# Two mixtures of experts: the products that build the slot map get operands of type fp32r, and the gate is carried in two columns

## The edit

`lane_hot` and `told` move out of `core.rows` (fp32) into the weight tiles `w2h` and `w2l`, which are declared fp32r; `tile_hot` stays in `core.rows`, one row up. So the map products have fp32r operands. As one fp32r number holds less of a gate than fp32 does, the gate goes in as a rounded part and the remainder: `told` has 23 columns more, and one zero column that makes the number even (70 instead of 46). Two small fp32r tiles hold the parts, and `gate_of` is the sum of two columns of the result. The constant table grows by 24 columns.

```diff
-                  ("minus_lane", P), ("token", T), ("spare", 2 * ST)):
+                  ("minus_lane", P), ("token", T), ("spare", 3 * ST + 1)):
...
-        lane_hot = core.rows[:, 0:4, :].rearrange("p a (b n) -> p (a b) n", n=P)
-        tile_hot = core.rows[:, 5, 0:2 * T * ST].rearrange("p (i m) -> p i m", m=ST)
-        told = core.rows[:, 6:8, :].rearrange("p a d -> p (a d)")[:, 0:2 * T * 2 * ST].rearrange("p (i c) -> p i c", c=2 * ST)
+        lane_hot = w2h[:, 0:4, :].rearrange("p a (b n) -> p (a b) n", n=P)
+        tile_hot = core.rows[:, 4, 0:2 * T * ST].rearrange("p (i m) -> p i m", m=ST)
+        TOLD = 3 * ST + 1
+        told = w2l[:, 0:3, :].rearrange("p a d -> p (a d)")[:, 0:2 * T * TOLD].rearrange("p (i c) -> p i c", c=TOLD)
+        gate_part = [sb(f"gate_part{n}", [P, T, 2], F32R) for n in range(2)]
...
                 dve.tensor_scalar(core.gate[:], core.gate[:], scale, None, ALU.mult)
+                dve.drain()
+            else:
+                dve.drain()
+            dve.tensor_copy(gate_part[0][:], core.gate[:])
+            dve.tensor_scalar(told[:, :, 3 * ST:TOLD], core.gate[:].rearrange("p t k -> p (t k)").unsqueeze(2), 0.0, None, ALU.mult)
+            dve.drain()
+            dve.tensor_tensor(gate_part[1][:], core.gate[:], gate_part[0][:].bitcast(F32), ALU.subtract)
             dve.wait_ge(counted, 1)
...
-            dve.tensor_tensor(told[:, :, ST:2 * ST].rearrange("p (k t) m -> p k t m", k=2),
-                              tile_hot.rearrange("p (k t) m -> p k t m", k=2),
-                              core.gate[:].rearrange("p t k -> p k t").unsqueeze(3).to_broadcast([P, 2, T, ST]), ALU.mult)
+            for c, part in enumerate(gate_part):
+                dve.tensor_tensor(told[:, :, ST * (c + 1):ST * (c + 2)].rearrange("p (k t) m -> p k t m", k=2),
+                                  tile_hot.rearrange("p (k t) m -> p k t m", k=2),
+                                  part[:].bitcast(F32).rearrange("p t k -> p k t").unsqueeze(3).to_broadcast([P, 2, T, ST]), ALU.mult)
...
-            dve.tensor_copy(core.gate_of[:], RP[:, 1, ST:2 * ST]).then_inc(gates_known, 1)
+            dve.tensor_copy(core.gate_of[:], RP[:, 1, ST:2 * ST])
+            dve.drain()
+            dve.tensor_tensor(core.gate_of[:], core.gate_of[:], RP[:, 1, 2 * ST:3 * ST], ALU.add).then_inc(gates_known, 1)
...
-            pe.matmul(RP[:, 1, 0:2 * ST], tab("ident"), tab("spare"), start=True, stop=False)
+            pe.matmul(RP[:, 1, 0:TOLD], tab("ident"), tab("spare"), start=True, stop=False)
...
-                op = pe.matmul(RP[:, 1, 0:2 * ST], lane_hot[:, i, :], told[:, i, :], start=False, stop=(i == 2 * T - 1))
+                op = pe.matmul(RP[:, 1, 0:TOLD], lane_hot[:, i, :], told[:, i, :], start=False, stop=(i == 2 * T - 1))
```

More of the change, by code:

```diff
@@ L79, in tables @@
     t["token"] = P * np.arange(T)[None] + p[:, None] - B * S
-    t["spare"] = np.concatenate([np.broadcast_to(B * S + p[:, None], (P, ST)), np.zeros((P, ST))], axis=1)
+    t["spare"] = np.concatenate([np.broadcast_to(B * S + p[:, None], (P, ST)), np.zeros((P, 2 * ST + 1))], axis=1)
     return np.concatenate([np.asarray(t[n], np.float32).reshape(P, -1) for n in TABLES], axis=1)
```

## What the kernel has to compute

```python
probs = softmax(x @ router_w)                 # [1024, 8]
top_w, top_i = jax.lax.top_k(probs, 2)
top_w = top_w / top_w.sum(-1, keepdims=True)
h = gelu(einsum('nc,ech->enh', x, w1))        # layer 0: 1024 hidden columns, layer 1: 2048
y = einsum('enh,ehc->enc', h, w2)
out = einsum('ne,enc->nc', comb, y)           # comb holds top_w at top_i
```

## Baseline

| what | value |
|---|---|
| time before, median of 3 | 2016.9 us (2013.92 to 2017.08) |
| the profiled execution: its time, its span | 2019.07 us, 2017.2 us |
| PE busy over the span | 1801.9 us (89%) |
| DVE busy over the span | 937.1 us (46%) |
| mean granted TensorE clock | 0.923 of full speed |
| map products L1432, first mixture | 882.10 us, for 7.06 us |
| map products L1432, second mixture | 1422.40 us, for 7.06 us |

### Profiler output for the unedited kernel

How to read it: one execution, slowest core, us unless ns; L and a number is a source line. 1 busy time by engine, 2 the same in 40 slices (tenths; PEclk the granted TensorE clock), 3 DMA queues, 4 the chain that set the end, 5 groups by cost and what they waited for, 6 DMA issues and landing times. The chain is left out here.

```text
span 2017.2 us, 38858 instructions
## 1 busy us (share of the span) xinstructions
PE 1801.9 (89%) x14860; PEld 1341.8 (67%) x14861; DVE 937.1 (46%) x1486; ACT 618.7 (31%) x1294; POOL 500.2 (25%) x394
## 2 busy tenths in 40 slices
PE   7999999999877787769999977678699999999996
PEld 5777777777634545458888842325588888888885
DVE  2444444444425534355547413635807483866800
ACT  2333333333211011015555521122133333333332
POOL 1211111111000001015555520000134443343432
PEclk9999999999977797769999977878699999999998
DMA  7211111010030000055656727350716364654612
GB/s 244 81 43 32 42 52 42 25 47 21 2 118 3 8 18 2 18 169 154 170 150 187 222 61 277 141 188 21 236 40 192 100 193 118 195 169 138 195 21 58
DMA packets 112036, 211.43 MB, mean 105 GB/s; under 512 B 8680, under 2 KB 29288, under 8 KB 111920
## 3 DMA queue, kind: packets, MB, share of 16 engines
q1 hardware_dynamic: 101648, 186.09, 27.2%
q0 software_dynamic: 10304, 24.12, 6.6%
HBM read 188.88 MB, written 23.40 MB: 105 GB/s over the span
## 5 line engine op out<-in xcount | busy, mean ns | idle before, releaser
L1356 POOL TENSOR_TENSOR x_hl<-rows,x_hh 128x512 fp32r<-128x512 f32 x138 | 189.7, 1375 | 266.2 <-ACT x_hh L1400 265.3
L1480 PE MATMUL x_YP<-x_w2l,x_hh 128*128 128x512 f32 x552 | 229.3, 415 | 4.7 <-DVE x_w2l L1309 4.1
L1458 PE MATMUL x_HP<-x_w1l,x_xh 128*128 128x512 f32 x552 | 221.5, 401 | 3.9 <-ACT x_xh L1379 3.9
L1307 DVE CAST x_w1h<-x_stage 128x1024 fp32r<-128x1024 f32 x96 | 111.4, 1160 | 231.7 <-PE x_HP L1463 230.1
L1481 PE MATMUL x_YP<-x_w2h,x_hh 128*128 128x512 f32 x552 | 217.6, 394 | 0.0
L1459 PE MATMUL x_HP<-x_w1h,x_xh 128*128 128x512 f32 x552 | 217.3, 394 | 0.0
L1385 ACT ACTIVATE rows<-x_HP 128x512 f32<-128x512 f32 x138 | 82.6, 599 | 371.4 <-PE x_HP L1463 371.4
L308 POOL TENSOR_TENSOR c_ctxl<-c_raw,c_ctxh 128x1024 fp32r<-128x1024 f32 x30 | 71.2, 2374 | 386.0 <-ACT c_ctxh L464 386.0
L1484 PE MATMUL x_YP<-x_w2h,x_hl 128*128 128x512 f32 x552 | 149.6, 393 | 0.0
L1463 PE MATMUL x_HP<-x_w1h,x_xl 128*128 128x512 f32 x552 | 149.6, 393 | 0.0
L1309 DVE TENSOR_TENSOR x_w2l<-x_stage,x_w2h 128x1024 fp32r<-128x1024 f32 x96 | 125.1, 1303 | 7.2
(11 more groups left out here) (265 smaller groups left out, 3164.4 us busy)
## 6 DMA issues: line engine op xcount, KB each, us to landing
x_stage<-in_w SPq DMA_DIRECT2D x192, 512.0 KB, 4.2
l_ctxT<-in_ctxT SPq DMA_DIRECT2D x32, 516.0 KB, 7.8
c_raw<-in_ctxT SPq DMA_DIRECT2D x32, 512.0 KB, 3.8
l_ctxn<-in_ctx SPq DMA_DIRECT2D x32, 512.0 KB, 6.5
c_maskt<-in_mask SPq DMA_DIRECT2D x8, 514.0 KB, 4.4
rows_out<-rows SPq DMA_DIRECT2D x16, 256.0 KB, 2.0
sums<-x SPq DMA_DIRECT2D x2, 2048.0 KB, 12.7
s_wqkv<-in_wqkv SPq DMA_DIRECT2D x1, 3072.0 KB, 10.1
```

Of the source, the lines that this page charges most:

```text
L1307: dve.tensor_copy(high, stage[:, q % RING])
L1356: pool.tensor_tensor(hl[:, 4 * c:4 * c + 4, :].rearrange("p k n -> p (k n)"), g[c % 2], hh[:, 4 * c:4 * c + 4, :].rearrange("p k n -> p (k ...
L1458: pe.matmul(HP[:, c % 2, :], xh[:, k, :], w1l[:, k, cols], start=(k == 0), stop=False)
L1480: pe.matmul(YP[:, 0, :], hh[:, k, :], w2l[:, k, :], start=(k == 0), stop=False)
```

## On the chip

Run time stayed within half a per cent, down by 0.37%.

The change made the kernel faster by a little. Its median is 2009.09 us (2003.5 to 2012.89, 9 runs) beside 2015.52 us of the kernel before on the same chip (2013.51 to 2024.0, 9 runs). The ratio is 0.9963, with a 95% interval of 0.9947 to 0.998. By medians that is 6.4 us.

What follows compares the result with a forecast made beforehand. PE was taken to bound the kernel, with a chain of engines taking turns around the map. Per mixture, 3.7 us saved less DVE's additions nets 3.1 us; 2016.9 - 6.2 = 2010.7 us, range 2006.8 to 2014.5 (8 in 10).

Steps and rivals of the forecast that it cites:

- The time, 2010.7 us forecast: Whole kernel: 3.1 us net gain per mixture, 6.2 us in all, taken from 2016.9 us.
- Sixteen instructions at 0.22 us, 3.5 us: Map products on PE: 32 instructions become 16, each 0.22 us at half clock, saving 3.5 us per mixture.
- columns would not count: Map products on PE: going from 46 to 70 columns should cost little, as 8-column products keep the same pace.
- The lower limit of 2.5 us: Map products: the second half of `lane_hot` comes about 1.2 us later, so they can't end much sooner than 2.5 us.
- If a single-pass product also has a shorter weight load, a little more goes; I put 3.7 us: Map products on PE: possible shorter weight loads raise the saving per mixture from 3.5 to 3.7 us.
- DVE's added cost, 0.53 us and some 0.1 us mostly hidden: DVE ahead of `lane_hot`: second gate product adds 0.53 us, small operations some 0.1 us, mostly within the wait for counts.
- The added sum of the two gate parts (`gate_of`) lies off the path: After `row_of` starts the gather: the sum adds nothing, since the first expert product waits last for gathered and split rows.
- All of it reaches the end: All later work of a mixture starts behind its chain, so the map's saving should reach the end once per mixture.
- The clock as the way to the other side: PE's clock rise postponed some 12 us per mixture, losing 12 us, time near 2023 us; slower by over 0.2%: 0.06.

## Looking back

### Why the prediction was right, and where its sizes were off

The main cause is the halved number of PE instructions in the map. An fp32 product is two instructions in the trace and an fp32r product is one, and each takes its turn of 0.22 us at the granted 1.2 GHz. Sixteen fewer per mixture took the map from 7.10 to 3.67 us in the first mixture and from 7.10 to 3.66 us in the second, measured from its first product to the copy of `row_of`, the row numbers that the map yields. With the operands read as fp32 again and all else kept, it took 7.13 and 7.14 us and the ratio of times was 0.9994 (0.998 to 1.0008), against 0.9963 (0.9947 to 0.998) for the change. With the fp32r products kept but each done twice it took 7.08 us in both mixtures, ratio 0.9997 (0.998 to 1.0014).

- **The time, 2010.7 us forecast, 2009.09 us measured.** A gain of 6.2 us was forecast. The medians differ by 6.4 us, and the shorter chains account for 2.93 + 3.00 = 5.9 us in the traces. The interval of the ratio stands for 4 to 11 us, so the closeness of the medians is partly luck. The gain per mixture was forecast as 3.1 us and measured as 2.93 and 3.00, also because terms that were off pulled against each other: the map gave 0.3 us less than forecast, and in the second mixture the way to the map cost 0.80 us and the way behind it gave 0.36 back.
- **Sixteen instructions at 0.22 us, 3.5 us: this held.** The map fell by 3.43 and 3.44 us. That columns would not count was right also: 46 and 70 columns of fp32r took 3.61 and 3.63 us, and 8 columns of fp32 in the router, the product that scores the experts, ran at 0.22 us per instruction at the same clock (15 in 3.3 us). The lower limit of 2.5 us that DVE's second half of `lane_hot` was to set did not bind: the products ran for 3.63 us.
- **"If a single-pass product also has a shorter weight load, a little more goes; I put 3.7 us": this term was mis-sized.** It measured 3.43 us. The remaining instructions came no faster: 3.49 us of weight loads for 16 is 0.22 us each, and one weight load's record has a median of 333 ns for fp32 and for fp32r alike. The Trainium skill, page "TensorE: Matmul & The Clock Gate", section "Back-to-back issue gap", says that in a stream of weight loads and matmuls the spacing is set by both together. The trace fits this: columns alone do not set the spacing, as nearly 9 times as many, 70 for 8, left it at 0.22 us. The Trainium skill, same page, section "Weight-path perf modes — Fast Weight Load (FWL) and DoubleRow", has a fast weight load that is on for 128 weights of a type that is not FP32; these runs show no gain of it from fp32 to fp32r, 333 ns for both.
- **DVE's added cost, 0.53 us and some 0.1 us mostly hidden: nearly right in size, with one piece from elsewhere.** The second gate product added 0.46 us (0.99 for two, 0.53 for one), and the way to the map grew by 0.48 us in the first mixture. The small operations stayed hidden: the first DVE operation behind the wait for the counts began 5.00 us after the mixture's first one before the change and 5.03 after, and 4.75 in the second mixture both times. In the second mixture the way to the map grew by 0.80 us, because DVE also stood still for 0.25 us ahead of a small operation for "issue", that is, for nothing that the profile shows, and with it that operation came 0.34 us later. With the gate in one fp32r column set, and so fewer DVE instructions, that wait was gone from the way to the map (10.68 us against 11.47).
- **The added sum of the two gate parts (`gate_of`) lies off the path: held.** From the copy of `row_of` to the first expert product it took 6.76 and 6.44 us, before the change 6.74 and 6.80. The weight splits, which the sum puts off, were done in time: in the second mixture the second piece, the last that this product needs, at 1428.83 us, the rows at 1430.72. That this stretch got 0.36 us shorter there comes from the gather: the rows reached PE 3.81 us after the copy of `row_of` began, 4.17 before; why was not tried.
- **All of it reaches the end: held, as far as one trace of each can show it.** From the second mixture's first operation to the end: 605.5 us before, 601.8 changed, 605.4 with the products read as fp32, 606.5 with the fp32r products doubled. With one gate column set it was 599.2, 2.2 us less than its shorter chain explains, so single traces of this stretch are good to some 2 us, against a saving of 3.7 here and 3.0 in the chain.
- **The clock as the way to the other side: it did not happen.** The forecast named as its strongest rival that a thinner map puts off the clock's rise by some 12 us in each mixture, for 12 us of loss in all. In the 4 us from the first expert product the granted clock was 0.50, which is 1.2 GHz, in both kernels and both mixtures. Over the 12 us from it the mean was 0.77 and 0.81 before and 0.82 and 0.79 after, so the rise came within these 12 us in both kernels.

### What to carry to other kernels

Where a chain of short products runs with few columns, count its PE instructions: in these traces a product with fp32 operands is two, and with fp32r operands one, at 0.22 us for each at 1.2 GHz (8 to 70 columns of fp32, 46 and 70 of fp32r). The gain reached the time because another engine waited for the last of them, DVE for 4.84 us. Carrying a value in two fp32r column sets, a rounded part and the remainder, cost PE next to nothing (3.63 us for the map with 70 columns, 3.61 with 46), but it cost the engine that writes the operands another pass (0.46 us here).

### What the runs showed of the hardware that was not expected

Stretches without any change of code move by more than one mixture gained. The clearest is the router just ahead of each mixture, 64 instructions of 8 columns. From the source view of its line (duration in ns as min/median/max, first and last start in us), in the kernel before and then in the changed one:

```profile
L675 PEld LDWEIGHTS s_AT<-s_rw,s_xT x64: 190/192/338, 857.1 to 867.6; 128*128 128x128 f32 x64
...
L675 PEld LDWEIGHTS l_LS<-l_rw,l_xT x64: 190/262/333, 1395.2 to 1407.7; 128*128 128x128 f32 x64
...
L675 PEld LDWEIGHTS s_AT<-s_rw,s_xT x64: 190/333/337, 859.5 to 873.6; 128*128 128x128 f32 x64
...
L675 PEld LDWEIGHTS l_LS<-l_rw,l_xT x64: 190/192/338, 1396.5 to 1405.3; 128*128 128x128 f32 x64
```

In the changed kernel the router of the first layer took 14.1 us from first to last start and that of the second 8.8 us; in the kernel before it was the other way about, 10.5 us and 12.5 us. The weight loads have two durations, near 190 and near 333 ns. In windows about these routers the granted clock was 0.65 (857 to 875 us) and 0.87 (1394 to 1409 us) in the changed kernel, and 0.69 in both before. With the map's operands read as fp32 again the two routers took 14.0 and 9.1 us, as in the changed kernel, so the number of map instructions does not decide it. So when a stretch of about 10 us falls to the slower clock or not, a single span moves by some 4 us, which is more than one mixture gained; that is why the account here rests on the cut-out chain and on repeated runs, not on one span against another. What decides it from run to run stays open.

The second such thing is a line of the profile: DVE's 0.25 us of "issue" in the second mixture. In the kernel before, DVE had a like wait of 0.28 us, but ahead of the operation that writes `expert_of`, behind the last write of the map's operands, where it delayed nothing. In the changed kernel, with more DVE instructions ahead of it, and in both experiments that keep the two gate column sets, it stands ahead of the operation that writes `x_tile` and on the chain. Its cause was not tried.
